# Waits carried by the passes themselves, and the null score joined once per half, in a two-layer macaron block

## The chip, the cores and the metric

The kernel runs as one program on all 8 cores of one Trainium2 chip. Each core takes 2 of the 16 sequences and works alone; there is no communication. The metric is the device time in microseconds of the slowest core. Before the change it is 309.08 us, the median of 3 runs (309.0 to 311.05 us).

## The reference

The input is x with 16 sequences of 256 rows of 128 numbers (fp32). A half-step feed-forward part stands on each side of the attention, in two different layers:

```python
x = x + 0.5 * _L0_ffn_ref(_layernorm(x), ...)      # 8 experts, top 2 of a sigmoid gate, squared ReLU
x = x + _L0_attn_ref(_layernorm(x), ...)           # 16 heads of 8, rotary half, a null key, causal
x = x + 0.5 * _L0_ffn_ref(_layernorm(x), ...)
x = x + 0.5 * _L1_ffn_ref(_layernorm(x), ...)      # 8 experts of 512, top 2 softmax, ReLU, biases
x = x + _L1_attn_ref(_layernorm(x), ...)           # 16 heads of 8, relative-position bias, causal
x = x + 0.5 * _L1_ffn_ref(_layernorm(x), ...)
```

What matters here is the softmax of the two attentions. In the first layer every row has one more key, the null key, which no mask hides:

```python
ks_full = jnp.concatenate([ksn, ks], axis=2)       # null key first
scores = qs . ks_full * sem_scale + qg . kg_full * geo_scale
scores = jnp.where(mask, scores, NEG)
probs = jax.nn.softmax(scores, axis=-1)
```

The second layer has no null key; its scores get a bias that depends on the distance of the two positions.

## The kernel before

Each core holds its two sequences as two streams, s0 and s1. Each stream goes through six stages: ffn0, attn0, ffn0, ffn1, attn1, ffn1. For every engine a stream is a Python generator that yields between steps, and a table of digits per engine (TURNS) says in which order the engine takes a step of stream 0, of stream 1, of the preparation of constants, or of the splitting of weights. So each engine has one fixed order of instructions, written out by hand; semaphores hold the engines together.

An attention stage of one stream goes like this. TensorE (PE) projects (L514), ScalarE (ACT) or VectorE (DVE) copies the result out of PSUM, ACT, DVE and GpSimd (POOL) stage high and low parts of q and k (L484 is the low part, written once for both engines), and PE transposes them (L525). Then PE computes the causal scores of each of the 16 heads for the first time (L535 for the first 128 rows against 128 keys, L536 for the other 128 rows against 256 keys) into one of four PSUM banks of the stream. DVE finds each row's maximum in `maxima` (L717 to L725): two passes for each head, a fused add of the mask or bias and a maximum with an accumulator (L723), each followed by an instruction that reads the accumulator into `top`. One pass is 128 columns wide, one 256. PE may overwrite the bank of a head once DVE has read it (s1_read). After 8 heads `place_maxima` (L727) writes the negated maxima in two fp32r parts into two spare rows of the staged q (L733, L735); PE transposes these again (L545), ACT copies them out (L627), and PE computes the scores for a second time, keys by rows, with the maximum already subtracted (L563, L564). ACT takes the exponential (L643), POOL sets the masked triangle to zero in the first layer (`keep`, L664), and PE multiplies by the values (L507). PE does not start the second scores of a stream before all its 16 heads have been read by DVE.

Three things in this are touched by the change.

- In `maxima` the wait for two new heads (s1_full) stands ahead of a copy of one column into `dve_carrier` (L720), once for every pair of heads. The copy's result is used by nothing. `keep` has a similar one-column product into `carrier` on POOL (L661), once for each pair of heads of the first layer.
- In the first layer each pass gets the null score of its head as the value from which the maximum starts: a column of `null_s`, one value for each partition. In the second layer it is the constant LEAST (-3.0e38). `null_s` is made on DVE (L754) ahead of the first pass.
- Three semaphores (distance_sum, curve_psum, curves_ready) order the preparation of the position curves.

The code calls the custom fused pass `tensor_tensor_reduce`; in the profile it is CUSTOM_DVE_ANT_0, and DVE_READ_ACCUMULATOR2_ANT reads its accumulator.

## Time and profile before

| what | value |
|---|---|
| median of 3 runs | 309.08 us (309.0 to 311.05) |
| the profiled execution's own time | 309.73 us |
| its span on the slowest core (core 4) | 307.9 us |
| spans of the 8 cores | 304.0 to 307.9 us |
| PE busy | 266.5 us (87%) |
| DVE busy | 228.9 us (74%) |
| ACT busy | 192.7 us (63%) |
| POOL busy | 134.6 us (44%) |
| first attention, both streams | about 55 to 113 us |
| second attention, both streams | about 180 to 252 us |

An engine's busy share is an average over stages with different limits. The views used here are: the page of the slowest core (busy time, chain of work that ended last), the groups of instructions by line with shapes kept apart, the timeline of one engine (start in us from the span's start, length in us, and in brackets the idle time before it with what ended it), the busy time in stretches, and the list of cores. Lengths of neighbouring DVE instructions overlap: what one costs in a row of them is the time from its start to the next one's start.

### The profile page before, as it was taken

How to read it: one execution, taken by the hardware profiler on the slowest of the kernel's cores; microseconds unless marked ns; L12 is line 12 of the kernel's file. 1: busy time of each engine (PE TensorE's matmuls, PEld its weight loads, DVE VectorE, ACT ScalarE, POOL GpSimd, SP SyncE). 2: the span in 40 equal slices, each digit the busy share in tenths (PEclk: the TensorE clock that was granted, in tenths of full speed). 3: DMA queues.
4: the chain of work that ended last, by engine and by line, in shares of the span. 5: the costliest groups of instructions: out<-in, count | busy, mean ns of one | idle time of the engine just before them, and what ended most of it. 6: DMA issues, size and time to landing. Idle time of an engine off the chain costs nothing.

```text
span 307.9 us, 5958 instructions; the slowest of 8 cores (304.0 to 307.9 us)
## 1 busy us (share of the span) xinstructions
PE 266.5 (87%) x1992; PEld 227.5 (74%) x1992; DVE 228.9 (74%) x824; ACT 192.7 (63%) x387; POOL 134.6 (44%) x182
## 2 busy tenths in 40 slices
PE   0599678876999999889999999969879798999995
PEld 0489667454756578779999999838566478989995
DVE  1898877489851359788997887967997848998672
ACT  1679697750755438688777777416537627767772
POOL 1024068660688804136665496331000105547753
PEclk9999799675555569999999999965556759999999
DMA  6999940000000000000299980000000000000000
GB/s 123 300 201 361 168 49 2 1 1 0 2 3 0 0 2 0 1 2 1 55 134 133 134 96 1 2 2 0 2 1 2 0 0 2 1 3 0 2 18 20
DMA packets 15712, 14.07 MB, mean 46 GB/s; under 512 B 1520, under 2 KB 13632, under 8 KB 15680
## 3 DMA queue, kind: packets, MB, share of 16 engines
q1 hardware_dynamic: 15680, 13.68, 24.6%
q8 instruction: 16, 0.26, 0.4%
q14 instruction: 16, 0.13, 0.2%
HBM read 12.36 MB, written 1.31 MB: 44 GB/s over the span
## 4 chain that ended last, share of the span: by engine, by line
PE 64%; DVE 18%; ACT 9%; issue 5%; DMA 1%; POOL 1%; SPq 0%; DVEq 0%; ACTq 0%; POOLq 0%
PE s_banks L228 7%; PE s_banks L258 6%; PE s_banks L252 6%; PE s_banks L230 6%; PE s_banks L229 6%; PE s_banks L507 6%; PE s_banks L253 6%; DVE s_junk L723 5%; PE s_banks L563 3%; PE s_banks L514 3%; PE s_banks L238 3%; PE s_banks L525 2%; ACT s_probs L643 2%; PE s_banks L169 2%; PE s_banks L575 2%
## 5 line engine op out<-in xcount | busy, mean ns | idle before, releaser
L357 POOL TENSOR_TENSOR s_h_lo<-s_h,s_h_hi 128x512 fp32r<-128x512 f32 x56 | 74.2, 1333 | 82.2 <-ACT s_h L339 78.1
L334 ACT ACTIVATE s_h_hi<-s_scaled 128x512 fp32r<-128x512 f32 x96 | 60.2, 632 | 22.9 <-DVE s_scaled L385 16.3
L385 DVE SCALAR_TENSOR_TENSOR s_scaled<-s_banks,b,s_wb 128x256 f32<-128x256 f32 x128 | 54.6, 477 | 12.9 <-PE s_banks L230 8.2
L228 PE MATMUL s_banks<-s_x_hi,ffn_up_hi 128*128 128x256 f32 x192 | 58.3, 304 | 3.0 <-DVE s_scaled L380 1.6
L229 PE MATMUL s_banks<-s_x_lo,ffn_up_hi 128*128 128x256 f32 x192 | 55.8, 291 | 0.0
L230 PE MATMUL s_banks<-s_x_hi,ffn_up_lo 128*128 128x256 f32 x192 | 55.7, 290 | 0.0
L252 PE MATMUL s_banks<-s_h_hi,ffn_down_hi 128*128 128x256 f32 x192 | 50.4, 285 | 0.0
L253 PE MATMUL s_banks<-s_h_hi,ffn_down_lo 128*128 128x256 f32 x192 | 49.7, 281 | 0.0
L339 ACT ACTIVATE s_h<-s_scaled 128x512 f32<-128x512 f32 x76 | 47.2, 621 | 0.0
L228 PEld LDWEIGHTS s_banks<-s_x_hi,ffn_up_hi 128*128 128x128 f32 x192 | 38.3, 200 | 5.7 <-DVE s_scaled L380 2.3
L258 PE MATMUL s_banks<-s_h_lo,ffn_down_hi 128*128 128x256 f32 x192 | 39.2, 288 | 0.9 <-DVE s_h_lo L395 0.9
L229 PEld LDWEIGHTS s_banks<-s_x_lo,ffn_up_hi 128*128 128x128 f32 x192 | 38.5, 201 | 0.1
L230 PEld LDWEIGHTS s_banks<-s_x_hi,ffn_up_lo 128*128 128x128 f32 x192 | 38.4, 200 | 0.0
L252 PEld LDWEIGHTS s_banks<-s_h_hi,ffn_down_hi 128*128 128x128 f32 x192 | 36.2, 189 | 0.3
L253 PEld LDWEIGHTS s_banks<-s_h_hi,ffn_down_lo 128*128 128x128 f32 x192 | 36.2, 188 | 0.0
L258 PEld LDWEIGHTS s_banks<-s_h_lo,ffn_down_hi 128*128 128x128 f32 x192 | 29.2, 189 | 1.6 <-DVE s_h_lo L395 1.2
L160 POOL TENSOR_TENSOR s_vare<-s_mv,first 128x2 f32<-128x2 f32 x12 | 2.6, 213 | 63.0 <-DVE s_mv L141 62.9
L380 DVE SCALAR_TENSOR_TENSOR s_scaled<-s_banks,s_wb 128x512 f32<-128x512 f32 x32 | 21.6, 686 | 6.2 <-PE s_banks L230 4.3
L563 PE MATMUL s_banks<-s_q2T,s_kT 26*128 26x256 f32 x64 | 21.7, 545 | 2.6 <-ACT s_oT L594 1.5
L305 ACT COPY s_wb<-s_banks 128x512 f32<-128x512 f32 x32 | 18.6, 580 | 7.9 <-PE s_banks L238 7.7
L507 PE MATMUL s_banks<-s_probs,s_v 128*32 128x256 f32 (+1 forms) x256 | 22.9, 508 | 0.0
L723 DVE CUSTOM_DVE_ANT_0 s_junk<-s_banks,mask,s_null_s 128x128 bf16<-128x128 f32 x64 | 22.8, 410 | 0.0
(157 smaller groups left out, 537.2 us busy)
## 6 DMA issues: line engine op xcount, KB each, us to landing
ffn_up_raw<-in_up SPq DMA_DIRECT2D x4, 512.0 KB, 10.7
ffn_down_raw<-in_down SPq DMA_DIRECT2D x4, 512.0 KB, 11.3
table_k<-curves_dram SPq DMA_DIRECT2D x16, 128.0 KB, 7.0
table_q<-curves_dram SPq DMA_DIRECT2D x16, 128.0 KB, 9.7
ffn_up_raw<-in_up SPq DMA_DIRECT2D x4, 256.0 KB, 7.2
ffn_down_raw<-in_down SPq DMA_DIRECT2D x4, 256.0 KB, 7.5
curves_dram<-s_curves SPq DMA_DIRECT2D x4, 256.0 KB, 8.7
wqkv<-in_wqkv SPq DMA_DIRECT2D x2, 192.0 KB, 4.0
```

Of the source, the lines that this page charges most:

```text
L228: mm(u, f.up_hi[:, k, :], m.x_hi[:, :], start=True, stop=False)
L229: mm(u, f.up_hi[:, k, :], m.x_lo[:, :], start=False, stop=False)
L230: last = mm(u, f.up_lo[:, k, :], m.x_hi[:, :], start=False, stop=True)
L252: mm(y, f.down_hi[:, k, :], h, start=k == 0, stop=False)
L253: mm(y, f.down_lo[:, k, :], h, start=False, stop=False)
L258: q = mm(y, f.down_hi[:, k, :], h, start=False, stop=last and i == 1 and f.b2 is None)
L334: nc.scalar.activation(m.h_hi[:, j % NH, :], m.scaled[:, j % NS, :], rounded).then_inc(s.hi_full, 1)
L339: nc.scalar.activation(m.h[:, j % NH, :], m.scaled[:, j % NS, :], rounded).then_inc(s.h_full, 1)
L357: nc.gpsimd.tensor_tensor(m.h_lo[:, j % NH, :], m.h[:, j % NH, :], m.h_hi[:, j % NH, :].bitcast(fp32), ALU.subtract).then_inc(s.lo_pool, 1)
L385: i = v.scalar_tensor_tensor(out=m.scaled[:, j % NS, k * T:(k + 1) * T], in0=s.ps[:, j % NU, k * T:(k + 1) * T], scalar=f.b1[:, 2 * j + k: ...
L507: i = mm(o, w.v[:, t, h, :], w.probs[:, h // 2 % NPR, h % 2, lo:hi], start=t == 0, stop=t == 1)
L723: i = v.tensor_tensor_reduce(out=w.junk[:, h % NJ, lo:hi], in0=s.ps[:, h % 4, lo:hi], in1=f.bias_q(h, t), scale=1.0, scalar=least, op0=ALU ...
```

## The change

The one-column copies on DVE and on POOL are left out, and the waits that they carried stand on the first pass of a pair of heads and on the first masking instruction of a pair. In the first layer all passes start from the constant LEAST. The null score joins the 8 maxima of a half at once, in `place_maxima`: one tensor_tensor with max over 2 x 8 columns, which signals a new semaphore, top_ready; the engine waits for that before it writes the negated maxima. The wait for the null score moves from the first pass to this instruction, and the difference null_s - top waits for top_ready instead of s1_read. The three semaphores of the curves become one that counts to 3. The tables of turns are unchanged.

```diff
@@ keep (POOL)
         pool.wait_ge(s.p_raw, 2 * pair + 2)
-        v.tensor_tensor(w.carrier[:, pair:pair + 1], g.eps[:, 0:1], g.eps[:, 0:1], ALU.mult)
         for at in (0, T):
@@ maxima (DVE)
         if h % 2 == 0:
             dve.wait_ge(s.s1_full, H * b + h + 2)
-            v.tensor_copy(w.dve_carrier[:, h % 4:h % 4 + 1], g.eps[:, 0:1])
         for t, (lo, hi) in enumerate(((0, P), (P, HC))):
-            least = w.null_s[:, t * H + h:t * H + h + 1] if f.null else LEAST
             i = v.tensor_tensor_reduce(out=w.junk[:, h % NJ, lo:hi], in0=s.ps[:, h % 4, lo:hi], in1=f.bias_q(h, t), scale=1.0,
-                                       scalar=least, op0=ALU.add, op1=ALU.max, accum_out=w.top[:, t, h:h + 1])
+                                       scalar=LEAST, op0=ALU.add, op1=ALU.max, accum_out=w.top[:, t, h:h + 1])
@@ place_maxima (DVE)
+        if f.null:
+            if half == 0:
+                dve.wait_ge(s.null_score, 1)
+            nulls = w.null_s[:, :].rearrange("p (t h) -> p t h", h=H)[:, :, here]
+            v.tensor_tensor(w.top[:, :, here], w.top[:, :, here], nulls, ALU.max).then_inc(s.top_ready, 1)
+            dve.wait_ge(s.top_ready, half + 1)
         v.tensor_scalar(at[:, :, :, KQ:KQ + 1], top, -1.0, None, ALU.mult).then_inc(s.slot_step, 1)
@@ attn_dve
-            dve.wait_ge(*(s.null_score, 1) if f.null else (g.load_tables, 16 * 4 * P // COPIES))
+            if not f.null:
+                dve.wait_ge(g.load_tables, 16 * 4 * P // COPIES)
...
     if f.null:
         yield
-        dve.wait_ge(s.s1_read, H)
+        dve.wait_ge(s.top_ready, 2)
@@ curves: distance_sum 1, curve_psum 1, curves_ready 1 become curve_step 1, 2, 3
```

On DVE this is the end of s0's first half of heads in the first layer, before (ISA is the pass, or with one output column the read of its accumulator; the name in brackets is the semaphore waited for):

```order
L723 ISA s0_junk,s0_top<-s0_banks,mask,s0_null_s 128x256
L723 ISA s0_top 128x1
L733 TENSOR_SCALAR s0_q_stage<-s0_top 128x2x8 [waits s0_kq_psum,s0_s1_read]
L735 SCALAR_TENSOR_TENSOR s0_q_stage<-s0_top,s0_q_stage 128x2x8 [waits s0_slot_step]
L720 COPY s0_dve_carrier<-first 128x1 [waits s0_s1_full]
L723 ISA s0_junk,s0_top<-s0_banks,mask,s0_null_s 128x128
```

and the same place now:

```order
L720 ISA s0_junk,s0_top<-s0_banks,mask 128x256
L720 ISA s0_top 128x1
L734 TENSOR_TENSOR s0_top<-s0_top,s0_null_s 128x2x8 [waits s0_null_score,s0_kq_psum,s0_s1_read]
L736 TENSOR_SCALAR s0_q_stage<-s0_top 128x2x8 [waits s0_top_ready]
L738 SCALAR_TENSOR_TENSOR s0_q_stage<-s0_top,s0_q_stage 128x2x8 [waits s0_slot_step]
L720 ISA s0_junk,s0_top<-s0_banks,mask 128x128 [waits s0_s1_full]
```

One instruction with a wait of its own has come in ahead of the placing of the maxima, the copy is gone, its wait stands on the pass, and the passes no longer read null_s. In the whole DVE program 32 copies are gone and 4 such instructions have come in.

On POOL this is a piece of the masking of the first layer, before:

```order
L661 TENSOR_TENSOR s0_carrier<-first 128x1 [waits s0_p_raw]
L664 AFFINE_SELECT s0_probs<-s0_probs 128x2x128 x2
L975 TENSOR_TENSOR ffn1_up_lo<-ffn1_up_raw,ffn1_up_hi 128x512
L973 TENSOR_TENSOR ffn1_down_lo<-ffn1_down_raw,ffn1_down_hi 128x512 [waits ffn1_hi]
L661 TENSOR_TENSOR s1_carrier<-first 128x1 [waits s1_p_raw]
```

and now:

```order
L663 AFFINE_SELECT s0_probs<-s0_probs 128x2x128 [waits s0_p_raw]
L663 AFFINE_SELECT s0_probs<-s0_probs 128x2x128
L978 TENSOR_TENSOR ffn1_up_lo<-ffn1_up_raw,ffn1_up_hi 128x512
L976 TENSOR_TENSOR ffn1_down_lo<-ffn1_down_raw,ffn1_down_hi 128x512 [waits ffn1_hi]
```

Here 16 one-column products are gone, and the first masking instruction of each pair holds the wait. Nothing else has changed its place on any engine.

## Rows read from the trace of the kernel before

**Rows 1.** The page, busy time of each engine: us (share of the span) and instructions.
```profile
PE 266.5 (87%) x1992; PEld 227.5 (74%) x1992; DVE 228.9 (74%) x824; ACT 192.7 (63%) x387; POOL 134.6 (44%) x182
```

**Rows 2.** Busy time by stretch, core 4: us, then each engine (instructions), PE clock, DMA.
```profile
68.90:76.50 7.60, 5.07 (x26) 3.51 (x26) 7.52 (x48) 0.58 (x1) 0.00 (x0) 0.50 0.00 0
76.50:78.80 2.30, 2.24 (x14) 1.72 (x14) 2.30 (x17) 1.43 (x4) 0.00 (x0) 0.50 0.03 7
78.80:113.00 34.20, 32.72 (x248) 22.04 (x248) 15.28 (x78) 17.89 (x44) 24.90 (x59) 0.50 0.00 1
213.00:229.00 16.00, 13.46 (x89) 9.55 (x86) 15.74 (x99) 6.24 (x12) 0.00 (x0) 0.50 0.01 2
```

**Rows 3.** PE timeline, core 4: start, us, line, in brackets idle before and what ended it.
```profile
76.56 0.75 PE L545 MATMUL s_banks<-ident_r,s_q_stage 128*128 128x128 f32 x4 [1.66 <-DVE s_q_stage L735]
...
228.95 0.75 PE L545 MATMUL s_banks<-ident_r,s_q_stage 128*128 128x128 f32 x4 [1.31 <-DVE s_q_stage L735]
```

**Rows 4.** Groups by line, DVE, shapes apart: shapes and count | busy us, mean ns | idle.
```profile
L723 DVE CUSTOM_DVE_ANT_0 s_junk<-s_banks,mask,s_null_s 128x256 bf16<-128x256 f32 x32 | 15.3, 478 | 0.0
L723 DVE CUSTOM_DVE_ANT_0 s_junk<-s_banks,table_q 128x256 bf16<-128x256 f32 x32 | 13.4, 420 | 0.0
...
L723 DVE CUSTOM_DVE_ANT_0 s_junk<-s_banks,mask,s_null_s 128x128 bf16<-128x128 f32 x32 | 11.0, 343 | 0.0
...
L723 DVE CUSTOM_DVE_ANT_0 s_junk<-s_banks,table_q 128x128 bf16<-128x128 f32 x32 | 9.1, 283 | 0.0
...
L720 DVE COPY s_dve_carrier<-first 128x1 f32<-128x1 f32 x32 | 4.7, 148 | 4.1 <-PE s_banks L536 4.1
```

**Rows 5.** The same view: one operation with a column as scalar, and with a constant.
```profile
L148 DVE TENSOR_SCALAR s_xn<-s_x,s_mv 128x128 f32<-128x128 f32 x16 | 3.9, 284 | 0.2
...
L1046 DVE TENSOR_SCALAR wqkv<-wqkv 128x128 f32<-128x128 f32 x1 | 0.2, 220 | 0.0
```

**Rows 6.** DVE timeline, core 4, first layer: the end of s0's second half.
```profile
74.57 0.15 DVE L720 COPY s_dve_carrier<-first 128x1 f32<-128x1 f32 x1
74.64 0.34 DVE L723 CUSTOM_DVE_ANT_0 s_junk<-s_banks,mask,s_null_s 128x128 bf16<-128x128 f32 x1
...
74.90 0.48 DVE L723 CUSTOM_DVE_ANT_0 s_junk<-s_banks,mask,s_null_s 128x256 bf16<-128x256 f32 x1
...
75.31 0.34 DVE L723 CUSTOM_DVE_ANT_0 s_junk<-s_banks,mask,s_null_s 128x128 bf16<-128x128 f32 x1
...
76.10 0.18 DVE L733 TENSOR_SCALAR s_q_stage<-s_top 128x16 fp32r<-128x16 f32 x1
76.31 0.19 DVE L735 SCALAR_TENSOR_TENSOR s_q_stage<-s_top,s_q_stage 128x16 fp32r<-128x16 f32 x1
76.42 0.18 DVE L779 TENSOR_TENSOR s_null_d<-s_null_s,s_top 128x32 f32<-128x32 f32 x1
```

**Rows 7.** DVE timeline, core 4, second layer: passes with a constant, then a copy.
```profile
224.31 0.29 DVE L723 CUSTOM_DVE_ANT_0 s_junk<-s_banks,table_q 128x128 bf16<-128x128 f32 x1
...
224.52 0.42 DVE L723 CUSTOM_DVE_ANT_0 s_junk<-s_banks,table_q 128x256 bf16<-128x256 f32 x1
...
224.86 0.15 DVE L720 COPY s_dve_carrier<-first 128x1 f32<-128x1 f32 x1
```

**Rows 8.** Timelines of DVE, POOL and PE, core 4: staging and transposing s1.
```profile
65.15 0.62 DVE L484 TENSOR_TENSOR s_q_stage<-s_qkv,s_q_stage 128x256 fp32r<-128x256 f32 x1
...
64.76 0.73 POOL L484 TENSOR_TENSOR s_k_stage<-s_qkv,s_k_stage 128x256 fp32r<-128x256 f32 x1
...
65.91 1.23 PE L525 MATMUL s_banks<-ident_r,s_k_stage 128*128 128x128 f32 x8
```

**Rows 9.** Line 661: count, duration ns min/median/max, first and last start us.
```profile
L661 POOL TENSOR_TENSOR s_carrier<-first x16: 184/193/241, 78.9 to 105.6; 128x1 f32<-128x1 f32 x16
```

**Rows 10.** Waits, core 4, 58 to 106 us: us in total, times, longest.
```profile
PE s_banks L535 <- DVE s_top L723: 2.3, 4, 1.1
```

**Rows 11.** All cores: us from first to last instruction, mean granted TensorE clock.
```profile
core 4: 307.9 us, clock 0.834
core 5: 304.0 us, clock 0.854
```

More of the change, by code:

```diff
@@ L242, in down @@
         if n == j == 0 and s.number == STREAMS - 1:
-            pe.wait_ge(g.curves_ready, 1)
+            pe.wait_ge(g.curve_step, 3)
         pe.wait_ge(s.hi_full, J0 + j + 1)
@@ L463 @@
 ATTN_SEMS = ("proj_psum proj_copied rotary_step qkv_ready hi_staged lo_staged slots_clear stage_ready null_prod null_score "
-             "kq_psum kq_copied s1_full s1_read slot_step slots_ready max_psum q2_ready s2_full s2_biased p_raw "
+             "kq_psum kq_copied s1_full s1_read top_ready slot_step slots_ready max_psum q2_ready s2_full s2_biased p_raw "
              "p_ready pv_done o_copied ob_psum null_in null_exp fin_step rows_biased att_ready aT_psum aT_ready out_psum")
@@ L834, in program @@
         load_const, load_later, load_attn, load_tables = (sem(n) for n in "load_const load_later load_attn load_tables".split())
-        const_ready, b2_step, b2_ready, distance_sum, curve_psum, curves_ready, curves_stored, scaled_qkv, stored = (
-            sem(n) for n in "const_ready b2_step b2_ready distance_sum curve_psum curves_ready curves_stored scaled_qkv stored".split())
+        const_ready, b2_step, b2_ready, curve_step, curves_stored, scaled_qkv, stored = (
+            sem(n) for n in "const_ready b2_step b2_ready curve_step curves_stored scaled_qkv stored".split())
         first = sb("first", [P, sum(FIRST.values())])
@@ L845, in program @@
                   pick=sb("pick", [WR, E], fp32r), lower=view["lower"],
-                  neg_half=view["neg_half"], eps=view["eps"], load_tables=load_tables, curves_ready=curves_ready, curves_stored=curves_stored)
+                  neg_half=view["neg_half"], eps=view["eps"], load_tables=load_tables, curve_step=curve_step, curves_stored=curves_stored)
         def split_matrices(name, blocks, stack):
@@ L934, in stream @@
             w.biased = fb("biased_scores", [P, NB, HC])
-            w.carrier, w.dve_carrier = fb("carrier", [P, PAIRS]), fb("dve_carrier", [P, 4])
             w.att, w.aT = norm.xn, norm.xT
@@ L1001, in _ @@
             load_chunks(sp, f1)
-            sp.wait_ge(curves_ready, 1)
+            sp.wait_ge(curve_step, 3)
             for n in range(4):
@@ L1028, in prepare @@
                 dve.wait_ge(load_later, LATER)
-                v.tensor_reduce(distance[:, :], rel[:, :].rearrange("p (h d) -> p h d", d=HD), AX.X, ALU.add).then_inc(distance_sum, 1)
+                v.tensor_reduce(distance[:, :], rel[:, :].rearrange("p (h d) -> p h d", d=HD), AX.X, ALU.add).then_inc(curve_step, 1)
                 yield
-                dve.wait_ge(curve_psum, 1)
+                dve.wait_ge(curve_step, 2)
                 near, far = far_bank[0:H, 0:P], far_bank[0:H, P:2 * P]
@@ L1041, in prepare @@
                 v.tensor_copy(curves[:, 3, 0:P], far)
-                v.memset(curves[:, 3, P:], NEG).then_inc(curves_ready, 1)
+                v.memset(curves[:, 3, P:], NEG).then_inc(curve_step, 1)
                 yield
@@ L1089, in prepare @@
                 pe.wait_ge(load_later, LATER)
-                pe.wait_ge(distance_sum, 1)
+                pe.wait_ge(curve_step, 1)
                 nc.tensor.matmul(far_bank[0:H, 0:P], distance[:, :], g.ident[:, :], start=True, stop=True)
-                nc.tensor.matmul(far_bank[0:H, P:2 * P], distance[:, :], flip[:, :], start=True, stop=True).then_inc(curve_psum, 1)
+                nc.tensor.matmul(far_bank[0:H, P:2 * P], distance[:, :], flip[:, :], start=True, stop=True).then_inc(curve_step, 1)
             pe.wait_ge(load_const, 16)
```

## Prediction, made before the changed kernel was run

> **What bounds the kernel now.** I read the page first. PE is busy for 266.5 of 307.9 us, DVE for 228.9 [rows 1], so on average the kernel is PE's, and a few cheap copies on DVE and POOL would be worth nothing. That average hides the two attention stages, so I went on to the busy time by stretch. From 68.9 to 76.5 us, while both streams look for their row maxima in the first layer, DVE is busy for 7.52 of 7.60 us and PE for 5.07; from 213 to 229 us, the same work in the second layer, DVE has 15.74 of 16.00 and PE 13.46 [rows 2]. The timeline of PE says what PE misses there: it stands idle for 1.66 us and then for 1.31 us ahead of the second transposes (L545) of s0's and of s1's second half, and both times what ends the wait is DVE's placing of the maxima, L735 [rows 3]. Ahead of that it waits for banks that DVE has not read yet, 2.3 us in four waits in the first layer [rows 10]. So in these two stretches, some 24 us, the time is that of a row of DVE passes. From 78.8 to 113 us it is the other way round: PE is busy for 32.72 of 34.20 us and DVE for 15.28 [rows 2], so whatever DVE gains there is hidden, but what it gained before is kept.
>
> **What the parts are worth.** Three edits touch DVE's row of passes.
>
> *The pass without a column as its scalar.* The trace of before has both forms side by side. With `null_s` a pass of 128 columns takes 343 ns and one of 256 takes 478; with a constant they take 283 and 420 [rows 4], 60 and 58 ns less. They also differ in the second operand (mask or table_q), which has the same type, width and memory. A second pair points to the scalar: TENSOR_SCALAR over 128 columns takes 284 ns with a column and 220 with a constant [rows 5]. In a row of passes what counts is start to start: 0.26 and 0.41 us with the column [rows 6], 0.21 and 0.34 with the constant [rows 7]. I take 0.06 us a pass, 0.12 us a head.
>
> *The copy.* It is 148 ns long [rows 4], but the next pass starts 0.07 us after it, at 74.64 behind 74.57 [rows 6]. Where DVE never stops it is worth 0.07 us. The Trainium skill ("VectorE: DVE Perf Modes", section "The DRAIN you can't avoid") says that the next operation does not start until the pipe is empty; by that a copy would be worth its whole 148 ns, and the 14 copies counted below 1.1 us more. The row disagrees with it, so the sum goes by 0.07; the larger value is a rival.
>
> *The added maximum.* No row shows it. The nearest are its neighbours, as long in columns and waiting for the instruction ahead of them just as it will: L733 to L735 is 0.21 us from start to start, where L735 to L779, with nothing to wait for, is 0.11 [rows 6]. It costs at least 0.11 and at most, with the two operands of the SCALAR_TENSOR_TENSOR, some 0.25; I take 0.21, and it is charged once per half, four times in all. Behind it on DVE stand the placing itself and so PE's L545. Its wait for the null score has long been met: L779, which reads the same tile, is at the end of the stage, and the score is ready before the first pass.
>
> Now where these lie.
>
> 1. *63.8 to 65.9 us.* s1's staging L484 on DVE stands behind two heads and one copy of s0, and PE's transposes of s1 start at 65.91, right behind its end at 65.77. The passes would bring it forward by 2 x 0.12 + 0.07 = 0.31 us, but PE needs POOL's half of the staging too, which ends at 64.76 + 0.73 = 65.49 [rows 8]. So 0.25 us.
> 2. *68.9 to 76.5 us.* The 48 DVE instructions [rows 2] are 10 heads (four instructions each), 5 copies, one placing (L733, L735) and L779. 10 x 0.12 + 5 x 0.07 - 0.21 = 1.34 us. PE has 2.5 us of idle time here to follow faster.
> 3. *76.5 to 78.8 us.* Three more heads and 2 copies, 0.50 us by the same prices. But PE is already busy for 2.24 of 2.30 us [rows 2]; I take half, 0.25 us, with ends of 0.1 and 0.5.
> 4. *78.8 to 113 us.* Nothing. s1's remaining heads are faster too, but PE is the bound. POOL loses 16 products of 193 ns [rows 9]; POOL is busy for 24.90 of 34.20 us here and the masks come before the values' turn on PE [rows 2]. Should PE, coming 2 us earlier, catch up with it, this would be the reserve.
> 5. *213 to 229 us.* Only the copies go, since the passes have the constant already, and no maximum is added. 8 copies stand between 213.7 and 227.2; one of them, at 219.2, lies beside PE's values. 7 x 0.07 = 0.49 us; since PE is at 13.46 of 16.00 [rows 2] I take 0.45.
> 6. *The rest.* Elsewhere copies of the second layer stand among feed-forward work that PE bounds. The single semaphore of the curves waits in the same places for the same instructions: nothing.
>
> The sum is 0.25 + 1.34 + 0.25 + 0.45 = 2.3 us. At the worst ends it is 0 + 1.30 + 0.1 + 0.2 = 1.6 (no start of s1 gained, the maximum at 0.25, PE hiding most of items 3 and 5), at the best 0.31 + 1.44 + 0.50 + 0.49 = 2.7 (the maximum at 0.11), or 3.0 with POOL's products giving back two of their 193 ns. The profiled execution took 309.73 us of its own time with a span of 307.9, so it would become 307.4. The median shown, 309.08, is 0.65 below that execution; the same gain makes it **306.8 us**, and all times below are against the median.
>
> **The rivals.**
>
> *The clock moves.* In both stretches PE runs at 0.50 of the full clock, the lower of its two levels (1.2 and 2.4 GHz), and up to 113 us too [rows 2]. How soon it gets the upper one back differs between cores that run the same program: core 5 has a mean of 0.854 and a span of 304.0, core 4 0.834 and 307.9 [rows 11]. A PE with fewer gaps ahead of its dense stretch may get it back earlier on the slowest cores. With 2.3 us gained and about 2.3 of those 3.9 us closed, the time is 304.5. For it: the idle times that go are PE's longest in the stage. Against: seven other cores had the same idle times and their clock came back at different points, so it is partly chance, and it can turn against the change. Chance 0.25.
>
> *PE takes the gain back.* PE's 5.07 of 7.60 us is at the low clock; if a faster DVE finds the banks not yet filled, or PE's fixed order makes it serve the other stream first, only about a third of the second and none of the third and first item arrive: 0.45 + 0.45 = 0.9 us, 308.2. For it: DVE already waits for PE just before 68.9 us, and 13.46 of 16.00 is not much room. Against: the idle times of 1.66 and 1.31 us [rows 3]. Chance 0.13.
>
> *A copy on the path costs its whole length.* Should the copy hold the engine for 148 ns where it really waits, 14 copies give 1.1 us more: 305.7. The starts 74.57 and 74.64 [rows 6] speak against it. Chance 0.04. It is what the Trainium skill's page "VectorE: DVE Perf Modes", section "The DRAIN you can't avoid", would have.
>
> *The wait costs more on the pass than on the copy, and the kernel gets slower.* 16 of the first layer's passes and 16 of the second's now hold the wait for PE themselves, which no row of before shows of this custom instruction. If a held pass needs a fresh start after its wait, the 14 on the path each pay for it. The bound from the rows is the 0.10 us that separates a waiting follower from a free one [rows 6]: 14 x 0.10 = 1.4 us, leaving 0.9, which is 308.2 again. Above 2.3 / 14 = 0.16 us each, the kernel is slower than before; at twice the row's price, 0.20, it is at 306.8 + 2.8 = 309.6. Against it: the copy's own wait, mostly met in advance, cost nothing that can be seen, and L733's 0.10 is that of a wait for the instruction right ahead. Chance 0.08, most of it at 309.6 rather than far above.
>
> That the change doesn't do what it says is out: the built order has the copies gone and the passes without `null_s`.
>
> **How the numbers follow.** The forecast, 306.8 with a range of its own of 306.0 to 307.6, gets 0.50; the others 0.25, 0.13, 0.04 and 0.08. The range that should hold the time 8 times in 10 runs from 303.6, somewhat below the clock's case, to 309.2, short of the slower case: **303.6 to 309.2**. About 1% is what a measurement of this kernel can tell from no change: 306.0 and 312.2 us. Below 306.0 are nearly all of the clock's case (0.24), half of the copy's (0.02) and the tail of the forecast beyond its own range (0.09): faster 0.35. Above 312.2 there is only a slower case with a bad clock on top: 0.04. The rest, 0.61, is within 1%, though most of that lies on the faster side.
>
> **What the profile after would show.** Right: first-layer passes of 283 and 420 ns and 0.55 us a head from start to start; the added maximum 0.2 us ahead of the next; DVE's busy time down by about 8 us (64 passes by 0.06 and 32 copies of 148 ns, less four maxima of 0.18); in the first layer PE's L545 of s0's second half 1.5 to 1.7 us earlier, PE's full stretch beginning 1.8 to 2 us earlier, and the second attention shorter by 0.4 to 0.5 us. Wrong in the price: passes still at 343 and 478 ns, which would mean that the mask and not the scalar was slow, and take 1.3 us from the sum. Wrong in the place: passes faster, but a new idle time of DVE on PE's L536 between them. Wrong in the whole: spans that differ by more than 1 us with the same starts up to 110 us, which can only be the clock's return.

## The result, and the profile after

The changed kernel took 307.67 us (median of 18 runs, 306.48 to 308.98) beside 308.85 us for the kernel before (18 runs, 308.1 to 311.35). The ratio is 0.9953 with a 95% interval of 0.9933 to 0.9973: 1.45 us less, a small gain whose interval leaves out 1 and lies inside 1%. On the median of 309.08 that the forecast started from it gives 307.6, where 306.8 was forecast: at the upper edge of the forecast's own range (306.0 to 307.6; the median itself, 307.67, is just outside it), well inside the wide one. The gain is 1.45 us of 2.3, so about a third did not arrive. The rest of this text is about that third.

The profiled execution took 308.35 us, its slowest core (core 5) has a span of 306.6 us. The page's line of engines answers to [rows 1], the lines by core to [rows 11]:

```profile
PE 266.4 (87%) x1992; PEld 228.4 (74%) x1992; DVE 224.2 (73%) x796; ACT 192.9 (63%) x387; POOL 132.5 (43%) x166
```
```profile
core 5: 306.6 us, clock 0.827
...
core 7: 304.1 us, clock 0.842
```

The passes by their shapes, as in [rows 4] (DVE, core 5; us busy and mean ns):

```profile
L720 DVE CUSTOM_DVE_ANT_0 s_junk<-s_banks,mask 128x256 bf16<-128x256 f32 x32 | 13.4, 419 | 0.0
...
L720 DVE CUSTOM_DVE_ANT_0 s_junk<-s_banks,mask 128x128 bf16<-128x128 f32 x32 | 9.1, 286 | 5.4 <-PE s_banks L536 5.4
```

With the mask and a constant they take 419 and 286 ns, where they took 478 and 343 with the column [rows 4]. It was the scalar and not the mask: the mask is still read, and the passes have the length of those with a constant in the second layer. The timeline of DVE, same core, at the end of s0's second half (start us, length us; the stretch of [rows 6]):

```profile
73.91 0.42 DVE L720 CUSTOM_DVE_ANT_0 s_junk<-s_banks,mask 128x256 bf16<-128x256 f32 x1
...
74.25 0.29 DVE L720 CUSTOM_DVE_ANT_0 s_junk<-s_banks,mask 128x128 bf16<-128x128 f32 x1
...
74.46 0.42 DVE L720 CUSTOM_DVE_ANT_0 s_junk<-s_banks,mask 128x256 bf16<-128x256 f32 x1
...
74.92 0.17 DVE L734 TENSOR_TENSOR s_top<-s_top,s_null_s 128x16 f32<-128x16 f32 x1
75.14 0.18 DVE L736 TENSOR_SCALAR s_q_stage<-s_top 128x16 fp32r<-128x16 f32 x1
75.35 0.19 DVE L738 SCALAR_TENSOR_TENSOR s_q_stage<-s_top,s_q_stage 128x16 fp32r<-128x16 f32 x1
```

A head is 0.55 us from start to start (73.91 to 74.46), and the added maximum L734 puts 0.22 us ahead of the placing (74.92 to 75.14). Busy times by stretch, which answer to [rows 2] (us, then PE, PEld, DVE, ACT, POOL, and the granted clock), and PE's two waits for the placing, which answer to [rows 3]:

```profile
69.20:75.60 6.40, 4.66 (x29) 3.54 (x27) 6.25 (x45) 0.59 (x1) 0.00 (x0) 0.50 0.00 0
...
77.80:112.00 34.20, 32.71 (x248) 21.82 (x247) 13.92 (x74) 17.85 (x44) 22.80 (x43) 0.50 0.01 1
```
```profile
75.59 0.75 PE L545 MATMUL s_banks<-ident_r,s_q_stage 128*128 128x128 f32 x4 [1.33 <-DVE s_q_stage L738]
...
227.25 0.75 PE L545 MATMUL s_banks<-ident_r,s_q_stage 128*128 128x128 f32 x4 [1.19 <-DVE s_q_stage L738]
```

From DVE's restart to PE's L545 it is now 69.25 to 75.59, 6.34 us, where it was 68.91 to 76.56 [rows 3]. DVE is still busy for 6.25 of 6.40 us and PE still waits 1.33 us for the placing: the bound of the stretch is the same, only shorter. Behind it PE is as full as before, 32.71 of 34.20 us.

**How stages are compared below.** Spans of cores differ by up to 4 us in one execution, so I cut every core at marks, each the end of one instruction, and compare the intervals: X0 (s1's first feed-forward, DVE L453), N (s1's null sum, TENSOR_REDUCE on DVE), P (s0's second placing, L738 after, L735 before), O (s0's second copy of its sums, ACT L594 before, L594 after too), A (s1's end of the first attention, L805 before, L809 after), F (s1's third feed-forward), S (s1's low part L484 in the second attention), Q (the last copy of q2T), B (end of the second attention), E (the end). Means over the 16 cores of two profiles each (the kernel of each text was profiled twice, below), with the least and the largest:

| interval | before, us | after, us | difference |
|---|---|---|---|
| start to X0 | 54.35 | 54.26 | -0.09 |
| X0 to N | 11.41 (9.83 to 12.04) | 11.63 (9.83 to 12.05) | +0.22 |
| N to P | 10.51 (10.41 to 10.54) | 9.11 (9.10 to 9.11) | -1.40 |
| N to O | 27.60 (27.36 to 27.67) | 25.78 (25.77 to 25.78) | -1.82 |
| O to A | 24.04 (22.32 to 24.38) | 24.34 (23.64 to 25.43) | +0.30 |
| A to F | 83.07 (82.99 to 83.27) | 83.21 (83.11 to 83.39) | +0.14 |
| F to S | 6.09 (5.81 to 7.43) | 6.53 (5.82 to 7.44) | +0.44 |
| S to Q | 21.68 (21.46 to 21.97) | 21.42 (21.11 to 21.54) | -0.26 |
| Q to B | 29.20 (28.34 to 29.61) | 28.94 (28.39 to 29.38) | -0.26 |
| B to E | 48.38 (48.34 to 48.42) | 48.51 (48.48 to 48.52) | +0.13 |

N to P lies within N to O; without it the differences sum to -1.20 us for the mean core, near the 1.3 us between the slowest cores of either pair of profiles (307.9 and 308.4 before, 306.6 and 307.1 after). So the change won 2.1 us where it was meant to, in N to O and in S to Q, and 0.26 us in Q to B, which varies by a microsecond with the clock in both kernels. The other intervals grew by 1.2 us in sum, among them B to E, which holds no edited instruction at all, and A to F, which holds five of the copies. The two profiles of one text differ by up to 0.3 us in the mean of X0 to N (11.26 and 11.55) and of O to A (23.91 and 24.16), so of these growths only A to F, F to S and B to E are clear of that.

### The profile page after: what moved, and what is told of

Same layout as the page of the kernel before. It is cut to its first block, busy times and chain, and to the rows that moved or that the text cites. A ratio compares the mean times of both kernels' runs of the same rounds, so it can differ in the third digit from the quotient of the medians.

```text
span 306.6 us, 5912 instructions; the slowest of 8 cores (304.1 to 306.6 us)
## 1 busy us (share of the span) xinstructions
PE 266.4 (87%) x1992; PEld 228.4 (74%) x1992; DVE 224.2 (73%) x796; ACT 192.9 (63%) x387; POOL 132.5 (43%) x166
## 3 DMA queue, kind: packets, MB, share of 16 engines
HBM read 12.36 MB, written 1.31 MB: 45 GB/s over the span
## 4 chain that ended last, share of the span: by engine, by line
PE 67%; DVE 16%; ACT 9%; issue 4%; DMA 2%; POOL 1%; SPq 0%; DVEq 0%; ACTq 0%; POOLq 0%
PE s_banks L228 7%; PE s_banks L258 7%; PE s_banks L252 6%; PE s_banks L229 6%; PE s_banks L230 6%; PE s_banks L253 6%; PE s_banks L507 6%; PE s_banks L563 4%; DVE s_junk L720 3%; PE s_banks L514 3%; PE s_banks L238 3%; PE s_banks L525 3%; DMA ffn_up_raw<-in_up 2%; ACT s_probs L643 2%; PE s_banks L575 2%
## 5 line engine op out<-in xcount | busy, mean ns | idle before, releaser
L720 DVE CUSTOM_DVE_ANT_0 s_junk<-s_banks,mask 128x128 bf16<-128x128 f32 x64 | 18.5, 352 | 5.4 <-PE s_banks L536 5.4
```

## The experiments

**Each text once more.** No edit.

> The kernel before once more, against itself: the ratio that the comparison gives to no change at all. Every theory expects 0.998 to 1.002 with 1 inside the interval. Its profile is a second draw of where each core's granted clock changes. If the end of each stage on the median core moves by 0.3 us or more between the two profiles of the same text, a difference of that size between single profiles of two kernels says nothing of an edit.

Measured: 309.12 us, ratio 0.9989, 0.9959 to 1.002. The median core came to A at 118.16 us, where the first profile has 116.52, and to the end at 306.03 against 304.79. Two profiles of one text thus differ by more than a microsecond in where marks fall, while the interval N to P has a median of 10.53 and 10.52 us. Absolute times of marks say little here. Intervals at an equal clock agree much better: N to P and N to O to 0.04 us, the long stage A to F to 0.1 us.

> The changed kernel once more. Every theory expects the ratio found before, 0.9953 with 0.9933 to 0.9973, again, so 0.9945 to 0.9965 here. Its profile is a second draw of the clock: VectorE's low part of s1 in the first attention (L484) is again 0.9 us long and ends no sooner than before if that stretch is a matter of overlap with GpSimd, and 0.62 us if the first profile was an accident.

Measured: 307.67 us, ratio 0.9946, 0.9916 to 0.9975. L484 of s1 lasts 0.93 us again.

**The two parts apart.** From the kernel before, the copies and products alone taken out (cut from the diff; on DVE 32 instructions go, 824 to 792, and not the 28 of the text below):

```
-            v.tensor_copy(w.dve_carrier[:, h % 4:h % 4 + 1], g.eps[:, 0:1])
-        v.tensor_tensor(w.carrier[:, pair:pair + 1], g.eps[:, 0:1], g.eps[:, 0:1], ALU.mult)
```

> The kernel before with all one-column copies and products out (28 instructions less on VectorE, 16 less on GpSimd), null score still in each pass. Theory of the prediction (0.07 us for each copy that lies on a path that VectorE sets): about 12 such copies, 0.35 us in the first attention's s0 half, 0.15 behind it, 0.45 us in the second attention, together -0.9 to -1.0 us, ratio 0.9965 to 0.9975. Rival (the added gain shown by the clock grid, nothing in steady state): 0 to -0.3 us. Rival (a copy costs its whole length of 148 ns): -1.8 us, ratio 0.994.

And both put back into the changed kernel, which leaves the null score's move (cut from the diff; their two buffers are allocated again too):

```
+            v.tensor_copy(w.dve_carrier[:, h % 4:h % 4 + 1], g.eps[:, 0:1])
+        v.tensor_tensor(w.carrier[:, pair:pair + 1], g.eps[:, 0:1], g.eps[:, 0:1], ALU.mult)
```

> The changed kernel with its copies and products put back, so that against the kernel before only the null score moves from each pass to one maximum per half. Theory of the prediction (0.06 us a pass, two passes a head, less one maximum of 0.2 us per half): 10 heads behind the restart of VectorE save 1.2 us less 0.2, with 0.1 to 0.35 behind them, together -1.1 to -1.3 us, ratio 0.9955 to 0.9965; VectorE from its restart at s1's null sum to s0's first placing takes about 6.65 us (7.65 before, 6.34 after). Passes are 420 and 285 ns. Rival (the passes' gain is taken back by PE or by the clock): 0 to -0.4 us. With copies_out the two parts add up to the whole change (-1.45 us) if they are independent; if both only hide the same wait, each alone is as large as the whole.

Measured: copies_out 309.26 us, ratio 0.9988, 0.9943 to 1.0034; join_only 308.61 us, 0.9973, 0.9942 to 1.0004. Both intervals hold 1, and the point values multiply to 0.9961. The timed runs don't separate parts of 0.3%; the traces do. The null sum and the second placing on core 0 of the kernel before, of copies_out and of join_only, in this order (DVE timelines, start and length):

```profile
64.10 0.41 DVE L754 TENSOR_REDUCE s_null_s<-s_null_qk 128x32 f32<-128x256 f32 x1
...
74.85 0.19 DVE L735 SCALAR_TENSOR_TENSOR s_q_stage<-s_top,s_q_stage 128x16 fp32r<-128x16 f32 x1
```
```profile
65.72 0.41 DVE L752 TENSOR_REDUCE s_null_s<-s_null_qk 128x32 f32<-128x256 f32 x1
...
76.10 0.19 DVE L733 SCALAR_TENSOR_TENSOR s_q_stage<-s_top,s_q_stage 128x16 fp32r<-128x16 f32 x1
```
```profile
65.14 0.41 DVE L759 TENSOR_REDUCE s_null_s<-s_null_qk 128x32 f32<-128x256 f32 x1
...
74.77 0.19 DVE L740 SCALAR_TENSOR_TENSOR s_q_stage<-s_top,s_q_stage 128x16 fp32r<-128x16 f32 x1
```

Start from start, less 0.22 for the different lengths: N to P is 10.53, 10.16 and 9.41 us, and 9.11 with both. The copies give 0.37 and the null score 1.12, which is 1.49 in sum, and both at once 1.42: the parts add up to within 0.07, nearly as the sum of the prediction assumed. From N to O on a core at the low clock the copies give 0.47 us (27.64 to 27.17), the null score 1.47, both 1.87. From S to Q join_only takes 21.96 us at the low clock as the kernel before does, and the changed kernel 21.53: there the whole gain is the copies'.

N to P has two parts. DVE first does three heads and the first placing, then stands idle for 0.41 us until PE has filled the next bank, and restarts. From the restart to P it takes 7.60 us before, 7.29 in copies_out, 6.59 in join_only and 6.29 in the changed kernel, so there the parts, 0.31 and 1.01, add up to within 0.01. The rest is an earlier restart: 2.93 us behind N before, 2.87, 2.81 and 2.82 in the other three.

copies_out also shows how little a single profile's span is worth, and that a gain of the mean core need not reach the time: over its six executions the mean core takes 303.9 us where it took 305.6 before, the slowest one 307.5 and 307.75 (medians). Six of its cores ended at 299.2 to 300.8 us, two at 305.0 and 305.2. The stretch 91 to 100 us on core 0 and on core 4 (columns as in [rows 2]):

```profile
91.00:100.00 9.00, 8.91 (x66) 5.46 (x65) 1.30 (x4) 5.33 (x14) 7.08 (x12) 0.50 0.01 2
```
```profile
91.00:100.00 9.00, 7.09 (x86) 4.69 (x86) 3.41 (x10) 7.11 (x19) 8.03 (x15) 1.00 0.00 0
```

The same program was granted the full clock (1.00, 2.4 GHz) on one core and half of it on the other, and did 86 matmul records in place of 66. The execution's time, 306.96 us, went by the cores that did not get it.

**The price of a copy.** Each DVE copy issued four times in the kernel before, each in a column of its own (cut from the diff; `dve_carrier` is widened to 8 columns; it is 96 instructions more on DVE, 824 to 920, and not the 84 of the text below):

```
-            v.tensor_copy(w.dve_carrier[:, h % 4:h % 4 + 1], g.eps[:, 0:1])
+            for k in range(4):
+                at = h % 4 // 2 * 4 + k
+                v.tensor_copy(w.dve_carrier[:, at:at + 1], g.eps[:, 0:1])
```

> The kernel before with each VectorE copy issued four times instead of once (84 more instructions, each into a column of its own). Theory (a copy costs 0.07 us start to start where VectorE sets the time): from the end of s1's null sum to the end of s0's second placing, 5 pairs with 3 more copies each, 15 by 0.07 to 0.074 is 1.05 to 1.1 us more, 11.6 us instead of 10.53; in the second attention 21 by 0.07 is up to 1.5 us more from s1's low part to the last q2T copy; together 3.0 to 3.5 us, ratio 1.009 to 1.012. Rival (each costs its length of 148 ns): 12.75 us in the first stretch and about 7 us in all, ratio 1.022. Rival (a copy is free as long as it is one, since the wait on the scores covers it): with four, under 0.5 us in the first stretch.

Measured: 313.06 us, ratio 1.0121, 1.0081 to 1.016. N to P is 11.62 us. The null sum, the restart of DVE with four copies and the pass behind them, and the second placing, on core 6:

```profile
65.00 0.40 DVE L756 TENSOR_REDUCE s_null_s<-s_null_qk 128x32 f32<-128x256 f32 x1
...
68.52 0.33 DVE L722 COPY s_dve_carrier<-first 128x1 f32<-128x1 f32 x4 [0.41 <-PE s_banks L536]
68.77 0.34 DVE L725 CUSTOM_DVE_ANT_0 s_junk<-s_banks,mask,s_null_s 128x128 bf16<-128x128 f32 x1
...
76.83 0.19 DVE L737 SCALAR_TENSOR_TENSOR s_q_stage<-s_top,s_q_stage 128x16 fp32r<-128x16 f32 x1
```

N to P holds six of the copies, one ahead of the restart and five behind it (the text above counts five pairs). So 1.09 us more is for 18 copies, 0.061 each, and taking six out gave 0.37, 0.062 each. The five behind the restart alone say the same: 15 more cost 0.90 us (7.60 to 8.50), five less give 0.31. The four copies in the lines above take 0.25 us from start to start. So a copy costs 0.06 us both ways, a little less than the 0.07 that the prediction read off one pair of starts [rows 6]. In the second attention 27 copies more stand from S to Q, 21 of them in the stretch that the prediction took as DVE's, and cost 1.27 us at the low clock (21.97 to 23.24), which is 0.06 for each of the 21. From A to F, 15 more cost 0.5 us (83.07 to 83.59), though five less gave nothing (83.05 in copies_out). The rival with the whole length of 148 ns is out. The Trainium skill ("VectorE: DVE Perf Modes", section "The DRAIN you can't avoid") has the next operation wait until the pipe is empty, but adds in the same place that one which is not held starts earlier. The prediction's rival took the first half alone; with 0.06 us for a copy of 148 ns the trace agrees with the second.

**Why s1 did not start earlier (item 1).** In the changed kernel DVE comes to s1's low part 0.3 us earlier in relation to POOL, but the instruction then lasts 0.93 us and not 0.62 [rows 8]. Changed kernel, core 5, timelines of DVE, POOL and PE:

```profile
65.17 0.93 DVE L484 TENSOR_TENSOR s_q_stage<-s_qkv,s_q_stage 128x256 fp32r<-128x256 f32 x1
```
```profile
65.09 0.73 POOL L484 TENSOR_TENSOR s_k_stage<-s_qkv,s_k_stage 128x256 fp32r<-128x256 f32 x1
```
```profile
66.25 1.23 PE L525 MATMUL s_banks<-ident_r,s_k_stage 128*128 128x128 f32 x8
```

The test gives the 0.3 us back ahead of this one step (cut from the diff; it also allocates `dve_carrier` again, which moves s1's buffers, as told further down):

```
+        if s.number == STREAMS - 1:
+            for k in range(4):
+                v.tensor_copy(w.dve_carrier[:, k:k + 1], g.eps[:, 0:1])
         low_part(v, w, 0).then_inc(s.lo_staged, 1)
```

> The changed kernel with four one-column copies put ahead of VectorE's low part (L484) of s1 in the first attention, nothing else. The 0.3 us that VectorE came earlier to this step are given back, so that its overlap with GpSimd's L484 is that of the kernel before. Theory (the time that VectorE won before this step was lost in it, 0.95 us instead of 0.65, because it ran beside GpSimd's own L484 for longer): the instruction is 0.6 to 0.67 us long again, it ends at the same time, and every later mark stays: end of s1's null sum 12.04 us behind the end of s1's first feed-forward on a core at the low clock, s0's second placing 9.11 behind that. Rival (its length has another cause, as the order of what ran before it): 0.95 us long again, null sum at 12.3, the end 0.3 us later.

Measured, core 0, both engines:

```profile
64.86 0.72 POOL L484 TENSOR_TENSOR s_k_stage<-s_qkv,s_k_stage 128x256 fp32r<-128x256 f32 x1
...
64.94 0.56 DVE L756 COPY s_dve_carrier<-first 128x1 f32<-128x1 f32 x4
...
65.42 0.45 DVE L484 TENSOR_TENSOR s_q_stage<-s_qkv,s_q_stage 128x256 fp32r<-128x256 f32 x1
```

It starts 0.56 us behind POOL's and lasts 0.45 (I had expected 0.6 to 0.67), and X0 to N is 12.04 and 12.05 us on the two cores at the low clock, the same as without the copies. Four instructions more on DVE cost nothing. Over the kernels, on all cores, DVE's L484 of s1 starts 0.08 (after), 0.15 (join_only), 0.34 (copies_out), 0.39 (before) and 0.56 us (here) behind POOL's, and in every one it ends 0.28 to 0.29 us behind POOL's end. So it is POOL that sets its end; both instructions read two operands from SBUF. The Trainium skill ("SBUF — State Buffer", section "SBUF: two separate sides") has the pair of ports that both engines use as a lock: whichever starts first keeps it for its whole instruction, the other one blocks. The trace agrees that the later one has to wait for the earlier; it is not blocked from its very start, since only 0.28 of the 0.42 us that the instruction takes alone are left when POOL ends.

**Feed-forward stages (A to F, B to E).** No edit touches B to E, and A to F only by five copies, whose removal alone gave 0.02 us. Yet they got 0.14 and 0.13 us longer in the mean. PE's mean matmul in them differs by no more than a nanosecond between the kernels. In B to E nothing is lost in the first 20 us; the loss is 0.07 us at 29 us and 0.14 at 46. The changed kernel allocates two small buffers less at the end of each stream's, so all of s1's buffers stand 64 bytes lower. Three runs put room back as an unused buffer, in the order room_kept, room_96 and room_32 (the last is 32 bytes wide and not 16):

```
+            w.carrier, w.dve_carrier = fb("carrier", [P, PAIRS]), fb("dve_carrier", [P, 4])
+            w.room = fb("room", [P, 24])
+            w.room = fb("room", [P, 8])
```

> The changed kernel with the two small buffers of the copies still allocated and used by nothing, which puts the second stream's buffers back to the addresses that they had before. The changed kernel's feed-forward stages, which no edit touches, are longer than before by a little and on every core: 83.15 instead of 83.05 us from the first attention's end of s1 to the end of its third feed-forward stage, and 48.51 instead of 48.38 from the second attention to the end. Theory (the addresses of the second stream's buffers): 83.05 and 48.38 again, 0.2 us less than the changed kernel, ratio 0.994 to 0.9955 to the kernel before. Rival (the waits, or the clock on entry): 83.15 and 48.51 again.

> The changed kernel with an unused buffer of 96 bytes a partition at the end of each stream's buffers. The second stream's feed-forward inputs stand at a byte address that is 32 modulo 128 in the changed kernel (83.15 and 48.50 us for the two marks, first attention's end to third feed-forward's end, and second attention's end to the end), 96 in the kernel before and room_kept (83.05 and 48.38), 64 in late_low_part (82.96 and 48.31), and 0 here. Theory (the address decides, multiples of 64 are best): 82.96 and 48.3. Rival (only the room itself or chance): 83.05 or more.

> The changed kernel with an unused buffer of 16 bytes a partition (32 as placed) at the end of each stream's buffers: the second stream's feed-forward inputs then stand 64 modulo 128, as in late_low_part, which had four copies more and the two marks at 82.96 and 48.31 us. Theory (that address gives the faster feed-forward): 82.96 and 48.31 on cores at an equal clock, 0.35 to 0.4 us less than the changed kernel (83.15 and 48.50), ratio 0.993 to 0.995 to the kernel before. Rival (it was another thing in late_low_part): 83.15 and 48.50, as room_96 had.

Measured, with the address of s1's x_hi modulo 128 as built:

| kernel | address modulo 128 | A to F, cores with the full clock back before 114.8 us | B to E | ratio |
|---|---|---|---|---|
| before, twice | 96 | 82.99 to 83.10 | 48.34 to 48.42 | 1 |
| room_kept, products_back | 96 | 83.00 to 83.11 | 48.34 to 48.41 | 0.9939 (0.9917 to 0.9962), of room_kept |
| copies_out, join_only | 96 | 83.01 to 83.09 | 48.35 to 48.47 on 14 cores, 48.51 and 48.52 on two of copies_out | 0.9988, 0.9973 |
| copies_four_b | 96 | 83.53 to 83.62 (20 copies for 5) | 48.36 to 48.40 | 1.0121 |
| after, twice | 32 | 83.11 to 83.28 | 48.48 to 48.52 | 0.9953, 0.9946 |
| early_heads (below) | 32 | 83.12 to 83.18 | 48.48 to 48.53 | 0.9936 |
| room_96 | 0 | 83.12 to 83.22 | 48.40 to 48.50 | one execution |
| room_32, late_low_part | 64 | 82.90 to 82.99 | 48.28 to 48.33 | 0.9951 (0.9929 to 0.9973), of room_32 |
| early_heads_16 (below) | 64 | 82.91 to 82.98 | 48.25 to 48.32 | 0.9923 |

The last column's intervals overlap; only the stages separate the kernels. The rows for B to E are the second attention's end (DVE, start and length) and the span, on one core each of before, after and room_32:

```profile
core 3 of [0, 1, 2, 3, 4, 5, 6, 7], span 304.7 us
...
255.91 0.42 DVE L805 TENSOR_TENSOR s_x<-s_banks,s_x 128x256 f32<-128x256 f32 x1 [1.20 <-PE s_banks L585]
```
```profile
core 5 of [0, 1, 2, 3, 4, 5, 6, 7], span 306.6 us
...
257.69 0.42 DVE L809 TENSOR_TENSOR s_x<-s_banks,s_x 128x256 f32<-128x256 f32 x1 [1.20 <-PE s_banks L585]
```
```profile
core 0 of [0, 1, 2, 3, 4, 5, 6, 7], span 305.8 us
...
257.08 0.42 DVE L809 TENSOR_TENSOR s_x<-s_banks,s_x 128x256 f32<-128x256 f32 x1 [1.20 <-PE s_banks L585]
```

304.7 less 256.33 is 48.4, 306.6 less 258.11 is 48.5, 305.8 less 257.50 is 48.3 us. So placement is shown to be worth 0.1 to 0.2 us a stage in either direction, for a reason that stays open: "multiples of 64 are best" fell with room_96. It is also not all that moves these stages: two cores of copies_out have the old address and took the long time, 48.51 and 48.52 us, for which no run has a reason. That the room in room_32 was worth 0.4 us in the trace and nothing in the timed ratio sets the limit of what such a ratio can see.

**POOL's products (item 4 of the prediction; the text below calls it item 6).**

```
         pool.wait_ge(s.p_raw, 2 * pair + 2)
+        v.tensor_tensor(w.carrier[:, pair:pair + 1], g.eps[:, 0:1], g.eps[:, 0:1], ALU.mult)
```

> The changed kernel with GpSimd's 16 one-column products alone put back, and the two small buffers kept at their place, so that it is to be read against room_kept. Theory (they stand in front of masks that nothing waits for at once, item 6): every mark as in room_kept, 9.11 us to s0's second placing, 25.77 from s1's null sum to s1's first oT copy, 49.4 to 50.2 to the attention's end by the clock. Rival (the masks are on a path once the passes are short): 16 by 0.2 us at most, 3.2 us; seen as 0.3 us or more between s1's null sum and oT or the attention's end.

Measured: one execution, 306.71 us; N to P 9.11, N to O 25.77 to 25.78, A to F 83.0 to 83.1, B to E 48.35 to 48.41 us, all as room_kept has them (the mark at 25.77 is s0's second copy, not one of s1 as the text says). Sixteen instructions of 193 ns on POOL, and the means of N to P, N to O and B to E moved by 0.01 us at most, and O to A takes 23.62 us at its shortest in both.

**A version that uses the idle time.** DVE stands idle for about 2 us at s1's projection. Digits of the order were changed: on DVE `0010100110000` to `0000101011000` (s0's heads 1 to 3 and 5 ahead of s1's steps), on PE `10` to `01` twice.

> The changed kernel with another order in the first attention: s0's heads 1 to 3 go before s1's rotary steps on VectorE, head 5 before s1's low part, and on PE s0's head 3 goes before s1's first projection and head 9 before the second. VectorE stands idle for about 2 us there today at s1's projection, and from its restart at s1's null sum it then has 2 heads less to do (8 instead of 10 in s0's second path, 0.55 us each). Theory (that VectorE stretch is on the path): s0's second placing 9.11 less 1.1, so 8.0 us behind s1's null sum, null sum itself up to 0.3 later, total -0.7 to -1.0 us against the changed kernel, ratio 0.991 to 0.993 to the kernel before. Rival (PE, which gets its work later for s1, then ends the stretch): the mark s1's null sum moves by 0.5 us or more and the gain is under 0.3 us. Rival (slower): s1's first projection starts 0.5 us later behind head 3 and everything of s1 with it, 0 to +0.5 us.

> The order of early_heads together with the room of room_32. Theory (the two gains add up, 0.3 to 0.6 us from the order of the first attention up to s1's first oT copy, 0.35 from the addresses): ratio 0.991 to 0.993 to the kernel before, 306.7 to 307.3 us beside a kernel before of 309.5. Rival (what the stages gain, the granted clock's changes at the end of the first attention and before the second take back): 0.9935 to 0.995, no better than the changed kernel.

Measured: early_heads 307.12 us, ratio 0.9936, 0.9912 to 0.996; with the room 307.01 us, 0.9923, 0.9892 to 0.9955. X0 to N fell from 12.04 to 11.42 us, but N to P rose from 9.11 to 9.46 although two heads less remained. X0 to O is 37.54 in place of 37.82: 0.3 us, not 0.7 to 1.0. (early_heads_16 has its room 16 bytes wide, `[P, 4]`, which places s1's buffers as room_32 does.) The timelines of DVE and POOL on core 5 of early_heads say where it went:

```profile
65.55 0.42 DVE L484 TENSOR_TENSOR s_q_stage<-s_qkv,s_q_stage 128x256 fp32r<-128x256 f32 x1 [0.35 <-ACT s_q_stage L614]
...
67.44 0.39 DVE L734 TENSOR_TENSOR s_top<-s_top,s_null_s 128x16 f32<-128x16 f32 x1
67.86 1.21 DVE L736 TENSOR_SCALAR s_q_stage<-s_top 128x16 fp32r<-128x16 f32 x1
69.10 0.19 DVE L738 SCALAR_TENSOR_TENSOR s_q_stage<-s_top,s_q_stage 128x16 fp32r<-128x16 f32 x1
```
```profile
65.58 0.97 POOL L484 TENSOR_TENSOR s_k_stage<-s_qkv,s_k_stage 128x256 fp32r<-128x256 f32 x1
66.51 1.28 POOL L978 TENSOR_TENSOR ffn_up_lo<-ffn_up_raw,ffn_up_hi 128x512 fp32r<-128x512 f32 x1
67.76 1.27 POOL L976 TENSOR_TENSOR ffn_down_lo<-ffn_down_raw,ffn_down_hi 128x512 fp32r<-128x512 f32 x1
```

A TENSOR_SCALAR over 16 columns, 0.18 us elsewhere, started at 67.86 just behind POOL's 1.27 us split of weights and lasted 1.21, up to 69.07, where POOL ended at 69.03. Without that 1.0 us the reorder would by an estimate have won some 1.3 (0.3 + 1.0). Neither theory had that. It also shows the other side of the lock: L484 of DVE, here 0.03 us ahead of POOL's, takes 0.42 us, and POOL's takes 0.97 and not 0.73. Moving POOL's split out of the way was not tried. Against the changed kernel both versions are within what the ratios can tell; against the kernel before, the last one has the lowest ratio of all, 0.9923.

## Why the prediction was right, and where it was not

**The prices held.** A pass is 57 and 59 ns shorter, 0.06 was taken. A copy is 0.06 from start to start, 0.07 was taken. The added maximum is 0.22 from start to start at s0's second half, where it bounds the stretch, and 0.21 was taken. That is the only one of its four places without a POOL instruction beside it; in the other three it is 0.24 to 0.42 us long and not 0.17.

**Item 1, 0.25 us: wrong, it is 0.** X0 to N is 9.83 to 12.04 before and 9.83 to 12.05 after. The step looked at where POOL's half ends (65.49) and took the time between it and DVE's end as DVE's own. Its rows had the sign that it was not: DVE's L484 lasted 0.62 us beside POOL's [rows 8] where it takes 0.42 alone. The lower end of the range had this case as 0.

**Item 2, 1.34 us: measured 1.31** (from the restart to PE's L545, 7.65 to 6.34 us). Most cores win 0.11 us more, as the restart itself comes earlier behind N; no item had that. N to P is shorter by 1.42 on them and by 1.40 in the mean.

**Item 3, 0.25 us: measured 0.45,** near its upper end of 0.5, so nearly the whole of what DVE gained: N to O fell by 1.87 us on cores at the low clock (27.64 to 25.77). PE was not in the way.

**Item 4, nothing: right** for POOL's products.

**Item 5, 0.45 us: measured 0.43** at the low clock throughout (S to Q 21.96 to 21.53).

**Item 6, "the rest", nothing: wrong by 0.27 us, against the change.** The freed buffers moved s1's others by 64 bytes, and the feed-forward stages got longer. That is an edit of the kernel which the prediction passed over.

**What the clock took: 0.44 us from F to S, in the opposite sense of the rival.** The prediction gave 0.25 to the case in which the full clock comes back earlier and adds to the gain, and said that it can turn against the change. It did. The busy time by stretch of the two cores 5, before and after, behind the mark F (199.12 and 199.77 us):

```profile
199.00:204.80 5.80, 2.95 (x18) 1.56 (x14) 4.64 (x24) 1.48 (x5) 3.13 (x9) 1.00 0.01 3
```
```profile
201.10:207.10 6.00, 4.87 (x14) 2.52 (x14) 3.20 (x15) 1.51 (x5) 2.84 (x8) 0.50 0.00 0
```

Before, core 5 has the full clock up to S and takes 5.82 us from F; after, it is at half of it and takes 7.44. Of 16 cores before, 11 have 5.82 us and 5 more; of 16 after, 4 have 5.82 and 12 more. On a core that keeps the full clock, F to S takes 5.82 us in both kernels, and 7.43 and 7.44 where it falls early, so the whole difference is the clock's. Nor is it one profile's draw: the mean over the cores is 5.99 and 6.19 us in the profiles of the kernel before and 5.82 in copies_out's, but 6.30 to 6.99 in all ten profiles with the moved null score. The median of the cores' granted clocks says the same over many executions: 0.849 over 60 of the kernel before, 0.852 over 6 of copies_out, 0.843 over 24 of the changed kernel and over 6 of join_only. So the lower clock goes with the null score's move. Not with it alone: copies_four_b, which has the old passes, has 6.82 us and 0.835. By what way it comes about stays open, since no run here sets the clock by itself.

O to A, 0.30 us longer in the table, is not shown to be a loss. The kernels with the change and other addresses have means of 23.86 to 24.28 us there, and the kernel before 23.91 and 24.16.

**DVE's busy time: 4.7 us less, not 8.** The step added up the lengths of instructions. The page counts time in which the engine is busy at all, and a copy of 148 ns lies for more than half of it beside the pass behind it. By starts it is 64 x 0.06 + 32 x 0.06 less 4 x 0.22, 4.9 us, less the 0.3 by which L484 is longer: 4.6.

**The rivals.** PE taking the gain back: no, item 3 arrived nearly whole. The copy's whole length: no. The wait costing more on a pass: no, a head is 0.55 us from start to start with it. The best end of the sum with two of POOL's products is 3.1, where the prediction wrote 3.0; nothing hangs on it.

In sum, at an equal clock the items are worth 0 + 1.42 + 0.45 + 0.43 = 2.3 us, as much as was forecast but in other parts. That the total agrees is partly luck: item 1 was 0.25 too high, item 3 and the earlier restart 0.31 too low. The addresses took 0.27 and the clock in F to S 0.44, which leaves 1.6, and the timed ratio says 1.45 (0.8 to 2.1). So the sum's steps in the first and second attention were mostly right; what it lacked were the two losses outside them.

## What to carry to other kernels

Price an instruction by the distance between starts in a row of its kind, not by its length; a copy of 148 ns cost 0.06 us here. Before counting on an instruction to end earlier, compare its length with that of the same form elsewhere: L484, L734 and L736 were longer wherever a POOL instruction that had started before them was still running, and no wait in the profile shows it. When an edit frees or adds a buffer, expect stages that it doesn't touch to move by 0.1 to 0.2 us, and keep the room while you compare. For a gain of half a percent, compare intervals between marks on cores at an equal clock: there two profiles agree to 0.04 us in a stretch that DVE bounds and to 0.1 in a long feed-forward stage, where the spans of one kernel's cores differ by 4.

## What was not expected of the hardware

- Three DVE instructions that read only SBUF, started behind a POOL instruction, end just after it: 0.28 us after it for L484 at any start from 0.08 to 0.56 us behind; the added maximum 0.24 to 0.42 us long instead of 0.17; a 16-column TENSOR_SCALAR 1.21 us long instead of 0.18. The passes, which read PSUM and SBUF, are 0.28 and 0.42 us long beside POOL too.
- The byte address of one stream's buffers is worth 0.2 us in the last 48 us of feed-forward work (48.30 to 48.50), and as much in the 83 of A to F (means of 82.98 to 83.21).
- Cores that run one program get the full clock at different points, for whole stretches. In copies_out cores 0 and 4 differ by 5.6 us of span: 2.7 of them from O to A, where the stretch of 10 us at the full clock lies, and 2.2 from X0 to N. In none of the 14 kept profiles did the slowest core, which sets the time, have the full clock between 80 and 105 us.
